# Other group sizes, the usual sequence first in the program, and one PSUM copy moved from VectorE to ScalarE

### Which function is being tuned?

```python
xn = _layernorm(x, axis=-1)
x = x + attn(xn, Wq, Wk, Wv, Wg, Wo, q_gain, lambda_param) + ffn(xn, Wg, W1, b1, W2, b2)

# attn: 16 heads, 4 key heads, head width 8; each head in two halves of width 4
v = v * sigmoid(xn @ Wg.T);  q, k = rotary(rms_norm(q)) * q_gain, rotary(rms_norm(k))
a1 = causal_softmax(q1 @ k1.T / 2) @ v1
a2 = causal_softmax(q2 @ k2.T / 2) @ v2
y = concat([a1 - lp * a2, a1 + lp * a2]) @ Wo.T

# ffn: 8 experts, 128 -> 256 -> 128, the best two of each row, weighted by softmax
h = relu(xn @ W1[e] + b1[e]);  out = sum over the two e of score[e] * (h @ W2[e] + b2[e])
```

### What does the change do?

Groups of 4, 7, 10 and 11 sequences replace those of 4, 6, 11 and 11; the number of tiles in all stays 156. The last group's 51 tiles start every 3 half-units and no longer every 3 1/3. The last gathers stand in sequence 29 in place of 30, and the combines behind them are shifted by one. The branch of TensorE and ScalarE has the usual form first and the general one second, on an inverted flag, and the last tail steps stand inside each branch. The copy of the transposed rows from PSUM, `xnT_evacuate`, is ScalarE's, in units 1 and 5, where it was VectorE's, in steps 2 and 6.

```diff
-SIZES = (4, 6, 11, 11)
+SIZES = (4, 7, 10, 11)
...
-X_HALF = {TILE_HALF + 10 * j // 3: j for j in range(TILES)}
+X_HALF = {TILE_HALF + (10 * j // 3 if j < TILE0[NG - 1] else 10 * TILE0[NG - 1] // 3 + 3 * (j - TILE0[NG - 1])): j
+          for j in range(TILES)}
...
 GATHER = {9: (0, 1, 2, 3), 14: (4,), 15: (5,), 16: (6,), 17: (7,), 18: (8,), 19: (9,), 21: (10, 11, 12), 22: (13, 14),
-          23: (15, 16), 24: (17, 18), 25: (19, 20), 30: tuple(range(21, NB))}
+          23: (15, 16), 24: (17, 18), 25: (19, 20), 29: tuple(range(21, NB))}
...
-           30: (21, 22, 23, 24), 31: (25, 26, 27, 28)}
-COMBINE_LAST = (29, 30, 31)
+           30: (21, 22, 23, 24, 25), 31: (26, 27, 28, 29)}
+COMBINE_LAST = (30, 31)
...
# TensorE
-            general_path = pe.value_load(big_i[0:1, 0:1], min_val=0, max_val=1)
+            usual_path = pe.value_load(small_i[0:1, 0:1], min_val=0, max_val=1)
...
                 for b in range(NB):
                     seq(b, general)
-
-            with pe.If(general_path):
+                for step in ("pv_t", "a_t", "attn_out"):
+                    misc_work[step](LAST)
+
+            with pe.If(usual_path):
+                all_sequences(False)
+            with pe.Else():
                 all_sequences(True)
-            with pe.Else():
-                all_sequences(False)
-            for step in ("pv_t", "a_t", "attn_out"):
-                misc_work[step](LAST)
...
# ScalarE
+            def xnT_evacuate(n):
+                act.wait_ge(xnT_psum, at(n, 1, 1))
+                nc.scalar.activation(xnT[:], misc[:, 0:S], ACT.Copy).then_inc(misc_evacuated, 1)
...
                     tiles(b * HALVES + 2 * u - 1)
                     tiles(b * HALVES + 2 * u)
+                    for n, at_unit in zip(ROWS[b], (1, 5)):
+                        if u == at_unit:
+                            xnT_evacuate(n)
...
-            with act.If(general_path):
+            def all_sequences(general):
                 for b in range(NB):
-                    seq(b, True)
+                    seq(b, general)
+                pv_evacuate(LAST)
+                aT_evacuate(LAST)
+
+            with act.If(usual_path):
+                all_sequences(False)
             with act.Else():
-                for b in range(NB):
-                    seq(b, False)
-            pv_evacuate(LAST)
-            aT_evacuate(LAST)
+                all_sequences(True)
...
# VectorE
                 dve.tensor_copy(big_i[:], big[:]).then_inc(setup, 1)
+                dve.tensor_scalar(small_i[:], big[:], -1.0, 1.0, ALU.mult, ALU.add).then_inc(setup, 1)
...
                     if k == first + 1:
                         xn_split(n)
-                    if k == first + 2:
-                        xnT_evacuate(n)
```

More of the change, by code:

```diff
@@ L66 @@
 SETUP = steps(CONSTANT_ONE=2, IOTA=8, BLANK=2, EGATE=1, MHALF=1, NMAX=1, EPS=1, QMUL_K=T, VALUE_ONES=10, ID16=1, IDB=1, NEG=3, GNEG=1,
-              GABS=1, GMAX=1, GSIGN=1, BIG=1, GTINY=1, BIG_INT=1, GAIN=1, QMUL=T, LAM=2, WO_A=1, WO=1, LESS_LAST=1, FM=1)
+              GABS=1, GMAX=1, GSIGN=1, BIG=1, GTINY=1, BIG_INT=2, GAIN=1, QMUL=T, LAM=2, WO_A=1, WO=1, LESS_LAST=1, FM=1)
 ALL_SETUP = SETUP["FM"]
@@ L234, in moe_attention_kernel @@
         big_i = sb("big_i", [P, 1], I32)
+        small_i = sb("small_i", [P, 1], I32)
         gsgn = sb("gsgn", [P, H])
@@ L899, in _ @@
             act.wait_ge(setup, ALL_SETUP)
-            general_path = act.value_load(big_i[0:1, 0:1], min_val=0, max_val=1)
+            usual_path = act.value_load(small_i[0:1, 0:1], min_val=0, max_val=1)
             prep_exps(0)
```

### What did one profiled run look like?

One profiled execution on the slowest core, in us unless ns is written; L12 is line 12 of the kernel. 1 busy time (PEld: TensorE's weight loads), 2 busy tenths in 40 slices (PEclk: granted clock), 3 DMA queues, 4 the chain that ended last, 5 costly groups with the idle time before them and its releaser, 6 DMA issues.

```text
span 830.2 us, 28385 instructions
## 1 busy us (share of the span) xinstructions
PE 685.1 (83%) x10932; PEld 429.7 (52%) x10932; DVE 608.8 (73%) x2275; ACT 508.7 (61%) x930; POOL 295.1 (36%) x302
## 2 busy tenths in 40 slices
PE   3387579979999979958999898987899999999770
PEld 2144245656666656535566555655555555665340
DVE  6769878887898887864778987656577777666732
ACT  0234635656676656646776666756678778888450
POOL 1400562017400447760111221777273330000774
PEclk9677767999999998998999999989999999999885
DMA  5800045574333334414433333543465554441222
GB/s 157 241 1 2 1 141 189 184 240 140 132 119 109 128 129 142 165 58 156 139 127 118 125 126 119 162 139 120 152 192 164 165 163 141 140 139 46 71 78 63
DMA packets 111589, 106.33 MB, mean 128 GB/s; under 512 B 13252, under 2 KB 86100, under 8 KB 111191
## 3 DMA queue, kind: packets, MB, share of 16 engines
q1 hardware_dynamic: 101960, 87.41, 32.1%
q0 software_dynamic: 8192, 16.79, 6.8%
q10 hardware_dynamic: 1296, 0.23, 0.2%
HBM read 25.34 MB, written 33.04 MB: 70 GB/s over the span
## 4 chain that ended last, share of the span: by engine, by line
PE 35%; DVE 29%; POOL 15%; issue 12%; ACT 4%; DMA 2%; SPq 1%; ACTq 1%; POOLq 0%; DVEq 0%
POOL x_slots L933 10%; PE pvbank L695 8%; POOL yg L948 5%; PE misc L525 3%; DVE hl L1322 3%; PE sbank L618 2%; DVE partial L1314 2%; PE misc L544 2%; PE ybank L728 2%; ACT probs L815 2%; DVE xn L1094 2%; DVE kpad L1276 1%; PE sbank L622 1%; PE hbank L716 1%; PE misc L574 1%
## 5 line engine op out<-in xcount | busy, mean ns | idle before, releaser
L815 ACT ACTIVATE probs<-sbank 128x1024 f32<-128x1024 f32 x320 | 327.4, 1025 | 67.4 <-PE sbank L618 25.1
L695 PE MATMUL pvbank<-probs,vw 128*32 128x128 f32 (+1 forms) x6144 | 220.3, 272 | 5.3 <-ACT probs L815 5.0
L948 POOL DMA_INDIRECT yg<-y_slots,pos_i x128 | 124.3, 971 | 167.6 <-DMA y_slots<-y_sb 97.2
L695 PEld LDWEIGHTS pvbank<-probs,vw 128*32 128x32 f32 x6144 | 135.5, 114 | 52.7 <-issue 22.4
L933 POOL DMA_INDIRECT x_slots<-xhl,pos_i x128 | 127.7, 997 | 83.3 <-DVE pos_i L1156 45.8
L825 ACT ACTIVATE y_sb<-ybank,y_scale 128x128 f32<-128x128 f32 x156 | 57.4, 368 | 108.1 <-PE ybank L733 105.2
L1322 DVE SCALAR_TENSOR_TENSOR hl<-hbank,hh 128x256 f16<-128x256 f32 x156 | 65.5, 420 | 75.3 <-ACT hh L830 71.4
L920 POOL TENSOR_TENSOR rstd<-vare,mhalf 128x2 f32<-128x2 f32 x32 | 22.5, 704 | 275.6 <-DVE vare L1063 274.9
L820 ACT ACTIVATE xgT<-ybank 128x256 f16<-128x256 f16 x156 | 60.6, 389 | 39.0 <-PE ybank L705 36.3
L830 ACT ACTIVATE hh<-hbank 128x256 f16<-128x256 f32 x156 | 59.9, 384 | 39.1 <-PE hbank L718 37.6
L525 PE MATMUL misc<-wproj_sb,xnT 128*128 128x232 f32 x128 | 40.8, 450 | 28.5 <-DVE xnT L1099 25.8
(11 more groups left out here) (181 smaller groups left out, 1294.4 us busy)
## 6 DMA issues: line engine op xcount, KB each, us to landing
wst<-wpack SPq DMA_DIRECT2D x156, 288.0 KB
xg<-x_slots SPq DMA_DIRECT2D x156, 64.0 KB
y_slots<-y_sb SPq DMA_DIRECT2D x156, 64.0 KB
x_slots<-zeros_h SPq DMA_DIRECT2D x2, 3264.0 KB, 13.2
out_y<-partial SPq DMA_DIRECT2D x32, 128.0 KB
x_slots<-xhl,pos_i POOLq DMA_INDIRECT x128, 2.2
yg<-y_slots,pos_i POOLq DMA_INDIRECT x128
x_slots<-zeros_h SPq DMA_DIRECT2D x1, 1984.0 KB, 12.8
```

What stands on the lines that cost most here:

```text
L695: last = pe.matmul(pvbank[32 * r:32 * r + 32, gp, q0:q0 + nq], window, ring[:, c:c + nq], start=(kind == LOW0 and n == 0), stop=(n == 1 an ...
L815: nc.scalar.activation(dst[:], src[:], ACT.Exp).then_inc(probs_ready, 1)
L948: pool.indirect_dma_start(yg[n % YG][:, t, k, :], None, y_slots[g], bass.IndirectOffsetOnAxis(ap=pos_i[:, k, c:c + 1], axis=0))\
```

### How long did it take before?

| what | value |
|---|---|
| time, median of 3 runs | 829.92 us (829.59 to 832.09) |
| the profiled execution's own time | 832.06 us |
| its span | 830.2 us |
| TensorE matmul busy | 685.1 us (83%) |
| TensorE weight load busy | 429.7 us (52%) |
| VectorE busy | 608.8 us (73%) |
| ScalarE busy | 508.7 us (61%) |
| GpSimd busy | 295.1 us (36%) |

### What was expected?

The prediction took the kernel to be bound by one chain ending in a queue of gathers that starts once the last expert tile is stored. 9 + 7 + 3 + 1 = 20 us off 829.9 gave 810 us, 8 in 10 between 800 and 820.

### Faster or slower?

The edit saved 3.8% of the run time.

The changed kernel takes 800.38 us (median of 4 runs, 795.01 to 802.64); the kernel before, run beside it, takes 831.0 us (829.59 to 833.45). The ratio is 0.9619, with a 95% interval of 0.9561 to 0.9677: 31.7 us less (26.8 to 36.5 us).

A forecast was written before the change was run, and what follows sets the result against it.

The forecast's parts named there:

- the term for the group sizes: Third group's scatters on GpSimd: moving group 2 by one sequence relieves them by perhaps 1 us.
- The end: Last group's tiles and closing 44 gathers: tiles end 16 half-units earlier, so the gathers start earlier, saving 9 us.
- The delay for which the prediction allowed: Last group's gathers: the fifth must also wait for a combine VectorE reaches only in sequence 30; no separate size given.
- The copy: Transposed rows: ScalarE reaches the copy a unit earlier, saving 7 us of TensorE's 25.8 us wait; much of it returns.
- The branch: TensorE before the first scores: falling through instead of jumping over the general sequence saves about 3 us of 4.72 us.
- the feared 840 us: Rival: 31 copies on ScalarE delay exponentials 0.42 us each, 13 us; tighter tiles give nothing, branch saves 3; slower 0.04.

### Why was the prediction right in direction and short by more than a third?

**The main cause.** The kernel became 31.7 us shorter (ratio 0.9619; from 829.9 us that is 798 us, just under the forecast range of 800 to 820 us), and four parts add up to it; each was measured alone in the kernel before. The denser last group gave 9.7 us, the copy on ScalarE 8.9 us, the new group sizes 7.9 us and the branch 2.0 us (not clear of zero), 28.5 us in all. Multiplied, the four ratios give 0.9661, inside the interval of the whole (0.9561 to 0.9677); the 3 us that are left lie within the noise. The prediction had 20 us, added from 9, 7, 1 and 3 us. The step that failed is the term for the group sizes.

**The group sizes: said 1 us, were 7.9 us.** The prediction said that moving group 2 (the third, counted from 0) by one sequence "relieves its scatters by perhaps 1 us". In the kernel before, SyncE waited 18.6 us for the 44 scatters of the third group, and TensorE stood 8.2 us for that group's first tile, in sequence 12; with the clock at the lower of its two levels for 10 us at the end of that wait and behind it, the sequence took 33.66 us in place of 22.92 us. With the new sizes alone the sequence took 22.92 us, and the kernel took 824.82 us against 833.23 us (ratio 0.9905, 0.9867 to 0.9942). With the old sizes put back into the changed kernel the stall was back, 8.2 us of it on TensorE, and the kernel took 813.43 us in place of 800.38 us, so in the changed kernel the sizes are worth some 13 us. The page of the profile before had the evidence in its row of the tiles' transposition (busy us, mean ns of one, idle us before it, and what ended that):

```profile
L705 PE MATMUL ybank<-id,xg 128*128 128x128 f16 x312 | 45.2, 228 | 12.7 <-DMA wst<-wpack 12.7
```

The mistake was not to ask where these 12.7 us stand: 8.2 us of them are one wait in one place, and the whole sequence became longer by more than that.

**How the sizes do it.** Two things change at once for that group: one sequence fewer to scatter, and a first tile whose turn is four tiles later. With one sequence's scatters left out of the kernel before, TensorE's wait fell from 8.2 to 3.0 us and the sequence from 33.66 to 27.32 us: the smaller group is about 6 us of the 10.7 us. That the later turn takes away the rest follows by what is left; it was not run alone.

**The end: said 9 us, were 9.7 us.** The prediction priced 16 half-units of attention (a half-unit is a twentieth of a sequence), between 8.2 and 16.3 us, at 9 us. The denser schedule alone, with its gathers and combines, took 823.84 us (ratio 0.9883, 0.9837 to 0.9929); the last group's tiles took 160.2 us in place of 172.0 us, between those two bounds, and the 44 gathers kept their 55 us. The delay for which the prediction allowed, a gather waiting for a combine in sequence 30, did not matter: in the changed kernel the gathers stood 0.3 us for combines. That the gathers hand on every microsecond by which they start earlier was right as well: in the changed kernel the first starts 37.8 us earlier and the last 37.4 us.

**The copy: said 7 us, were 8.9 us.** The prediction expected most of TensorE's 25.8 us of waiting to return behind VectorE's next copy. With the copy moved alone the kernel took 825.59 us (ratio 0.9893, 0.9843 to 0.9942). From 130 to 504 us, 14.8 us of waiting for the copy became 6.0 us more of waiting for the projection's copy, so less returned than expected there. In that trace a part of the lead, 3.7 us, was lost again between sequences 17 and 22, so how much of the copy's gain reaches the end is known from the times alone (4.8 to 13.1 us). ScalarE was not held up enough to matter: 31 copies of 380 ns are 11.8 us of work, and the kernel still became shorter, so the feared 840 us did not come near.

**The branch: said 3 us, were 2.0 us.** The branch alone started the first scores at 29.38 us in place of 33.25 us, and the kernel took 828.86 us (ratio 0.9976, 0.9943 to 1.0008), which is consistent with 3 us and with nothing. The prediction had read 4.7 us before the first scores, in which TensorE waited for nothing that the profile shows, as the price of jumping over the general form. On such a jump the Trainium skill ("Runtime: NRT & Kernel Launch", section "Instruction fetch mechanics") states that a taken branch whose target lies outside the instructions held costs a fetch before execution goes on. The traces agree: in the kernel before, 16 KB of instructions move from 30.41 to 31.71 us, inside that wait, and with the usual form right behind the branch both the wait and the transfer are gone. That TensorE waited for this transfer and nothing else no run shows.

### What carries over to other kernels?

A sum of idle time in the page says nothing of where it stands: before a wait is priced, ask the trace for the longest single one and its place, since here 8.2 us in one spot gave 7.9 us when they went, nearly as much as 25.8 us in 16 waits (8.9 us), of which a part came back behind the next copy. Where groups of work pass through a scatter or another serial stage, set the size of each group against the time at which its first consumer's turn comes; here one sequence moved between two groups, and with it a first tile four tiles later, removed a whole stall. The same view shows what is left: in the changed kernel SyncE still waits 11.4 us for the scatters of the last group, and TensorE 2.6 us for that group's first tile. SyncE's longest wait for scatters, 24.2 us, is for the first group's.

### What did the runs show that was not expected?

The stretch up to about 160 us differs between executions of the same code, by the granted clock of TensorE. Before sequence 4 the group sizes change nothing on TensorE, only the size of transfers that clear slots in DRAM, yet with them alone the first four sequences ended 1.2 us later than in the trace before, by steps of 33.21 and 27.42 us in sequences 2 and 3 where the trace before has 35.97 and 23.44 us. In the records of the granted clock, which is either 1.00 or 0.50 there, the clock rises to 1.00 at 135.9 us in the trace before and stays; in the trace of the sizes alone it is at 0.50 from 130.0 to 143.7 us. The denser last group changes nothing at all before sequence 21, and with it alone the steps of sequences 2 and 3 were 33.49 and 27.36 us, with the clock at 0.50 from 128.9 to 142.5 us.

The four executions of the changed kernel go in order of their mean granted clock: 795.01 us at 0.930, 798.65 at 0.926, 802.12 at 0.917 and 802.64 at 0.914. Traces of single executions should therefore not be compared to better than some microseconds without regard to that clock.
